# K/V tiles from the second part on, one register load on ScalarE, and VectorE making some of the one-hots in an edge aggregation

**Profiler page.** One profiled execution on the slowest core, in us unless ns is written; L12 is line 12 of the kernel. 1 busy time (PEld: TensorE's weight loads), 2 busy tenths in 40 slices (PEclk: granted clock), 3 DMA queues, 4 the chain that ended last, 5 costly groups with the idle time before them and its releaser, 6 DMA issues. The chain is left out here.

```text
span 1045.0 us, 24268 instructions
## 1 busy us (share of the span) xinstructions
PE 878.9 (84%) x5088; PEld 711.2 (68%) x5089; DVE 576.9 (55%) x1836; ACT 683.7 (65%) x1933; POOL 517.3 (49%) x523
## 2 busy tenths in 40 slices
PE   2956688987999989999899987603999999998795
PEld 1745466865788667777677766503999999998452
DVE  5889957996878866766533345640222222221375
ACT  1728479999888888898898846501555555554442
POOL 1547657737777777772777741776100000000773
PEclk9976889999999999999999995556999999999898
DMA  8533223313333333331336759341222222221353
GB/s 265 193 116 102 77 77 96 93 47 102 103 103 105 104 107 103 107 102 32 107 108 206 224 171 322 139 176 61 72 70 70 70 70 70 70 70 56 111 158 105
DMA packets 74846, 118.63 MB, mean 114 GB/s; under 512 B 12837, under 2 KB 54617, under 8 KB 74745
## 3 DMA queue, kind: packets, MB, share of 16 engines
q0 software_dynamic: 23664, 64.65, 20.6%
q1 hardware_dynamic: 39056, 41.09, 12.0%
q10 hardware_dynamic: 12024, 11.76, 3.4%
HBM read 90.53 MB, written 26.92 MB: 112 GB/s over the span
## 5 line engine op out<-in xcount | busy, mean ns | idle before, releaser
L353 POOL DMA_INDIRECT w_all<-h_table,w_all x393 | 388.6, 989 | 177.0 <-issue 109.7
L888 PE MATMUL bank<-w_all,spread 128*128 x1268 | 325.0, 398 | 34.4 <-ACT spread L425 16.2
L888 PEld LDWEIGHTS bank<-w_all,spread 128*128 128x128 f32 x1268 | 236.7, 195 | 99.3 <-issue 70.8
L425 ACT ACTIVATE spread<-spread,w_all 128x128 f32<-128x128 f32 x634 | 274.5, 480 | 0.9 <-ACT spread L422 0.6
L422 ACT ACTIVATE spread<-node_numbers,w_all 128x128 f32 x634 | 216.6, 389 | 62.0 <-PE bank L888 45.9
L614 DVE TENSOR_TENSOR nodes<-nodes,bank 128x256 f32 x317 | 132.1, 417 | 111.2 <-PE bank L888 88.4
L1443 POOL DMA_INDIRECT w_all<-expert_out,fetch_row x50 | 48.3, 966 | 247.9 <-issue 247.3
L1282 ACT COPY w_now<-w_all 128x1024 f32 x64 | 67.0, 1048 | 126.3 <-PE bank L1349 70.0
L1349 PEld LDWEIGHTS bank<-tile_zT,w_now 128*128 128x128 f32 x1024 | 125.4, 193 | 3.2
L1349 PE MATMUL bank<-tile_zT,w_now 128*128 128x128 f32 x1024 | 125.6, 276 | 0.0
L1365 PE MATMUL bank<-w_all,tile_hT 128*128 x512 | 120.9, 379 | 0.0
(11 more groups left out here) (221 smaller groups left out, 976.5 us busy)
## 6 DMA issues: line engine op xcount, KB each, us to landing
w_all<-in_L_ffn_w_dram SPq DMA_DIRECT2D x32, 512.0 KB, 5.8
tile_z<-routed_z SPq DMA_DIRECT2D x64, 128.0 KB, 2.0
expert_out<-tile_y ACTq DMA_DIRECT2D x64, 128.0 KB, 1.7
h_table<-w_all SPq DMA_DIRECT2D x25, 256.0 KB, 2.1
w_all<-h_table,w_all POOLq DMA_INDIRECT x393
out_dram<-w_all SPq DMA_DIRECT2D x24, 128.0 KB
nodes<-in_x_dram SPq DMA_DIRECT2D x4, 640.0 KB, 16.0
routed_z<-zeros SPq DMA_DIRECT2D x17, 128.0 KB, 1.7
```

Of the source, the lines that this page charges most:

```text
L353: G.indirect_dma_start(m.fetched[:, g_all % RING, h, :], None, m.h_table, bass.IndirectOffsetOnAxis(ap=index[:, k % 2, g, h:h + 1], axis=0 ...
L425: A.activation(to(h), to(h), ACT.Relu, scale=field(2, h), bias=field(1, h)).then_inc(s["spread_made"], 1)
L888: last = T.matmul(pair_tile[J % 3], spread[:, J % RSP, h, :], m.fetched[:, bass.ds(at, 1), h, :].rearrange("p a d -> p (a d)"), start=(h = ...
```

**Starting point.**

| | before |
|---|---|
| median of 3 runs | 1047.18 us (1046.86 to 1049.91) |
| the profiled execution | 1047.0 us, span 1045.0 us |
| TensorE busy | 878.9 us (84%) |
| ScalarE busy | 683.7 us (65%) |
| VectorE busy | 576.9 us (55%) |
| GpSimd busy | 517.3 us (49%) |
| gathers of fetched rows (line 353) | 393, 388.6 us busy, 177.0 us idle before them |
| adds of pairs (line 614), 280 to 320 us of the span | 23 |
| the same, 480 to 520 us | 23 |
| the same, 560 to 600 us | 24 |

**Task.**

```python
xn = _layernorm(x)                                        # 3125 x 256
h = xn @ weight_l
agg = segment_sum(edge_weight[:, None] * h[src], dst)     # 50000 edges (here src and dst as the reference calls edge_col, edge_row)
x = x + agg + bias_l + xn @ weight_r + bias_r + mix(xn)   # mix: k, v = layernormed heads; kv = k^T v / N; (xn wq) kv wo + bo
z = _layernorm(x)
x = x + layernorm(z + top-2 of 16 experts(z))             # 256 -> 512 -> 256, softmax weights
```

**Patch.** The 25 K/V tiles start at the third pair of the second part and come once in eight pairs, before at the third pair of the third part and once in six; the fold goes from pair 252 to pair 248, the mix tiles from 264 to 260, the first load of expert weights from group 22 of the last part to group 18. ScalarE reads its eight group and eight bucket numbers with one register load. From pair 171 on, VectorE makes the second one-hot of each pair with an even number, in one operation (equal, then multiply), and TensorE waits for it on a semaphore of its own.

```diff
@@ -209,11 +209,26 @@
 LATE = 2
 BACK = 8
 SORT_STEPS = 16
-KV_FIRST, KV_EVERY = J0[2] + 2, 6
+KV_FIRST, KV_EVERY = J0[1] + 2, 8
 FOLD = KV_FIRST + KV_EVERY * NT + 2
 MIX_FIRST, MIX_EVERY = FOLD + 12, 2
 W1_FIRST = FOLD - J0[PN - 1] + 14
 assert MIX_FIRST + MIX_EVERY * (NT - 1) + 3 < JT
+
+
+def by_dve(J):
+
+    return J >= J0[PN - 2] and J % 2 == 0
+
+
+def made_by_dve(J):
+
+    return sum(by_dve(q) for q in range(J + 1))
+
+
+def made_by_act(J):
+
+    return 2 * (J + 1) - made_by_dve(J)
 
 
 def halves(k, g):
@@ -278,7 +293,7 @@
         xn = m.fetched[:, 0:3, :, :].rearrange("p a h d -> p (a h) d")
         hs = m.fetched[:, 3:3 + TB, :, :]
 
-        names = ("consts packed numbers edges cleared wl_loaded w_loaded stats var_ready rooted norm_ready xn_ready xt_psum xt_ready h_psum "
+        names = ("dve_spread consts packed numbers edges cleared wl_loaded w_loaded stats var_ready rooted norm_ready xn_ready xt_psum xt_ready h_psum "
                  "h_ready counted summed quad_ready quad_psum tabled shown placed closed table index_ready link act_link "
                  "arrived free paired added spread_made prepared prep_read kv_psum squared reduced kv_rooted kv_ready "
                  "kv_used kv_folded mixed_psum mixed_ready weff_psum weff_ready mix_psum mix_added w1_in")
@@ -399,8 +414,8 @@
             A.copy(wkv[:, 1, :], m.bank[5][:, :]).then_inc(s["prep_read"], 1)
             A.copy(woT[:, :, :], m.bank[7][:, :].rearrange("p (c d) -> p c d", c=DC)).then_inc(s["prep_read"], 1)
 
-            place_of = [act.alloc_register(f"group{u}") for u in range(8)]
-            bucket_of = [act.alloc_register(f"spread_bucket{u}") for u in range(8)]
+            numbers_of = [act.alloc_register(f"{what}{u}") for what in ("spread_bucket", "group") for u in range(8)]
+            bucket_of, place_of = numbers_of[0:8], numbers_of[8:16]
 
             def spread_weights(J):
                 k = max(q for q in range(PN) if J0[q] <= J)
@@ -409,8 +424,7 @@
                     act.wait_ge(s["tabled"], k + 1)
                     act.wait_ge(s["table"], k + 1)
                 if j % 8 == 0:
-                    act.load(place_of, rows[0:1, k, 1, j:j + 8])
-                    act.load(bucket_of, rows[0:1, k, 0, j:j + 8])
+                    act.load(numbers_of, rows[0:1, k, 0:2, j:j + 8])
                 g = act.snap(place_of[j % 8], min_val=G0[k] + 1, max_val=G0[k] + GROUPS[k])
                 g = act.snap(g - (G0[k] + 1), min_val=0, max_val=GROUPS[k] - 1)
                 b = act.snap(bucket_of[j % 8], min_val=0, max_val=NT - 1)
@@ -418,10 +432,11 @@
                 numbers = iota_w[:, :].rearrange("p (b r) -> p b r", b=NT)[:, bass.ds(b, 1), :]
                 field = lambda x, h: fields[:, k % 2, x, h, bass.ds(g, 1)]
                 to = lambda h: spread[:, J % RSP, h:h + 1, :]
-                for h in range(2):
+                own = range(1 if by_dve(J) else 2)
+                for h in own:
                     A.activation(to(h), numbers, ACT.Square, scale=-1.0, bias=field(0, h)).then_inc(s["act_link"], 1)
-                for h in range(2):
-                    act.wait_ge(s["act_link"], 2 * J + h + 1)
+                for h in own:
+                    act.wait_ge(s["act_link"], made_by_act(J) - len(own) + h + 1)
                     A.activation(to(h), to(h), ACT.Relu, scale=field(2, h), bias=field(1, h)).then_inc(s["spread_made"], 1)
 
             def square(i):
@@ -599,6 +614,25 @@
                 c.link(V.tensor_tensor(abs_g.bitcast(I32), high, low, ALU.bitwise_or))
                 V.tensor_scalar(neg_g, abs_g, -1.0, None, ALU.mult).then_inc(s["table"], 1)
 
+            numbers_of = [dve.alloc_register(f"dve_{what}{u}") for what in ("spread_bucket", "group") for u in range(8)]
+
+            def spread_second(J):
+                k = max(q for q in range(PN) if J0[q] <= J)
+                j = J - J0[k]
+                dve.wait_ge(s["tabled"], k + 1)
+                dve.wait_ge(s["table"], k + 1)
+                if j // 8 != spread_loaded[0]:
+                    spread_loaded[0] = j // 8
+                    dve.load(numbers_of, rows[0:1, k, 0:2, j // 8 * 8:j // 8 * 8 + 8])
+                g = dve.snap(numbers_of[8 + j % 8], min_val=G0[k] + 1, max_val=G0[k] + GROUPS[k])
+                g = dve.snap(g - (G0[k] + 1), min_val=0, max_val=GROUPS[k] - 1)
+                b = dve.snap(numbers_of[j % 8], min_val=0, max_val=NT - 1)
+                wait(dve, s["paired"], J - RSP + 1)
+                numbers = iota_w[:, :].rearrange("p (b r) -> p b r", b=NT)[:, bass.ds(b, 1), :]
+                V.tensor_scalar(spread[:, J % RSP, 1:2, :], numbers, fields[:, k % 2, 0, 1, bass.ds(g, 1)],
+                                fields[:, k % 2, 1, 1, bass.ds(g, 1)], ALU.is_equal, ALU.mult).then_inc(s["dve_spread"], 1)
+
+            spread_loaded = [-1]
             mixes = 0
 
             def add(k, j):
@@ -719,6 +753,7 @@
                 pass
             keep_rows(1)
 
+            dve.wait_ge(s["numbers"], 16)
             for k in range(PN):
                 work, pieces, done = window_work(k), work_pieces(k), 0
                 steps = PAIRS[k] - 4 if k else pieces // 2
@@ -727,6 +762,8 @@
                     if J >= LATE:
                         kb = k if j >= LATE else k - 1
                         add(kb, J - LATE - J0[kb])
+                    if J + LEAD < JT and by_dve(J + LEAD):
+                        spread_second(J + LEAD)
                     while done < min(pieces, -(-(j + 1) * pieces // steps)):
                         next(work)
                         done += 1
@@ -882,7 +919,8 @@
                 at = pe.snap((arrivals + (RING - 1)) & (RING - 1), min_val=0, max_val=RING - 1)
 
                 pe.wait_ge(s["arrived"], pe.snap(arrivals & 511, min_val=1, max_val=GT))
-                pe.wait_ge(s["spread_made"], 2 * (J + 1))
+                pe.wait_ge(s["spread_made"], made_by_act(J))
+                wait(pe, s["dve_spread"], made_by_dve(J))
                 wait(pe, s["added"], J - 2)
                 for h in range(2):
                     last = T.matmul(pair_tile[J % 3], spread[:, J % RSP, h, :],
```

**Effect.** The kernel needs nearly the same time, 0.34% more.

The changed kernel takes 1050.88 us (median of 10, 1049.96 to 1053.59), the kernel before 1048.62 us (median of 10, 1046.54 to 1050.36). The ratio estimated from all of these runs is 1.0034, with a 95% interval of 1.0024 to 1.0045; the two medians by themselves give 1.0022. So it is slower by 0.2 to 0.3%; 1038 us was predicted. The profiled execution is the longest of the ten (1053.59 us, span 1051.6 us) and that of before (span 1045.0 us) was 1.6 us under its median, so some 4 of the 6.6 us between the two spans are not the change's.

The account below looks back on a forecast made before the run. The prediction took ScalarE's pairs to bound the kernel, then TensorE's; 6 and some 4 us gained against about 5 lost put the last index 5 to 8 us sooner, the tail adds 2 to 3: 1038 us, between 1029 and 1045.

Parts of the forecast that it names:

- ScalarE sets the pace, 1.54 us a pair, and falls to 1.25: Last two parts: ScalarE's two Squares and two Relus take 1.54 us a pair, falling to about 1.25, no longer the limit.
- TensorE then takes 1.6 us a pair, 6 us sooner in the fourth part, 4 in the third: TensorE becomes the limit at 1.6 us a pair against 1.69, saving 6 us in the fourth part, some 4 in the third.
- About 5 us later in the second part: Second part: it now carries six K/V tiles, which makes it about 5 us later there.
- The last index comes 5 to 8 us sooner: Border before the last part: VectorE's index, for which GpSimd sat idle 18.78 us, comes 5 to 8 us sooner.
- The tail after the last gather: End of the last part: pairs no longer held by ScalarE, giving 2 to 3 us.
- VectorE's halves, 0.2 us every second pair, fit in its idle time: VectorE's added one-hots, about 0.2 us every second pair by estimate, fit in its idle time.
- The rival that the prediction named: VectorE's waits and loads hold TensorE in the last two parts, second part's 5 us stay: 1053 us; slower given 0.09.

**Why the prediction was wrong.**

**The outcome.** The kernel became slower by 0.2 to 0.3% (1050.88 us against 1048.62). Neither half of the change brought a gain: with the K/V tiles put back and all the rest kept the kernel took 1.0005 of the time before, with the K/V tiles alone moved 1.0008, with the tiles moved and no one-hots on VectorE 1.0002. Only both together made the loss.

The main cause that the moved tiles brought no gain is what they did to the second part: they delayed the index with which GpSimd begins the third part from 223.92 to 242.69 us, and from there 196 gathers ran back to back to the last part, so that what the tiles gave back later only took up GpSimd's idle of 18.78 us before the last part, which shrank to 0.92. In the five kernels whose first tile and order of work are those of the change the index came at 240.9 to 243.3 us, in the two with the tiles in the third part at 222.8 and 223.9. In the profile the sum is: 18.8 us later, 5.2 us more for the 196 gathers (256.2 us, before 251.1), 17.9 us less idle; the last part opens 6.1 us later, and VectorE's last add begins 4.9 us later (some of it not the change's, for the execution profiled was the slowest of the ten). The count by pairs says the same of TensorE: 24.9 us lost up to pair 98, 9.8 and 7.4 us won back up to pair 237. Work that is moved on a full engine costs in one place what it gives in the other; the 7.7 us that did not come back are near what pairs 46 to 56 lost (10.9 us) beyond one tile's own 3.3 us, that is, the stall at the first tile and the slow clock behind it; this is an estimate and not shown by itself.

The step from no gain to a loss is VectorE's one-hots, 0.2 to 0.3%; where on the path they cost it is open. And it hangs on the stall: with the first tile four pairs later, and the same one-hots, the kernel took 1045.57 us, 0.9981 of before.

**"ScalarE sets the pace, 1.54 us a pair, and falls to 1.25": wrong.** The prediction added the lengths of the two Squares (0.68 us) and the two Relus (0.86). They overlap. Where ScalarE ran freely in the kernel before, its pairs began 1.36 us apart (timeline of ScalarE):

```profile
178.27 0.68 ACT L422 ACTIVATE spread<-node_numbers,w_all 128x128 f32 x2
178.86 0.86 ACT L425 ACTIVATE spread<-spread,w_all 128x128 f32<-128x128 f32 x2
179.63 0.68 ACT L422 ACTIVATE spread<-node_numbers,w_all 128x128 f32 x2
```

Pairs 98 to 171 came every 1.79 us and pairs 171 to 237 every 1.73 us, so ScalarE had slack before anything was taken from it. The groups of the kernel before from 360 to 470 us, the stretch that the prediction read, have a row that it left out: TensorE's matmuls of the pairs waited for ScalarE's one-hots for 0.5 us in all.

```profile
L888 PE MATMUL bank<-w_all,spread 128*128 x254 | 62.3, 387 | 3.0 <-DVE nodes L614 1.7 <-ACT spread L425 0.5 <-SPq L317 0.4
```

TensorE itself was full: busy for 124.8 us from 252 to 383 us and for 112.0 us from 383 to 498 us, all but 9.2 of these 246 us. With the K/V tiles put back and the relief kept the idle before the last part was 20.80 us, not shorter.

**"TensorE then takes 1.6 us a pair, 6 us sooner in the fourth part, 4 in the third": sizes too small, and of no use.** Pairs 98 to 171 gained 9.8 us, 171 to 237 gained 7.4. This is the work that the K/V tiles took away: a tile costs TensorE 1.9 us of keys and about 1.4 us of accumulation, which the prediction left out (with the accumulation of every tile cut to one matmul the kernel took 1043.06 us).

**"About 5 us later in the second part": the step that failed.** It was 18.8 us at the index and 24.9 us by the end of that part. The prediction counted six tiles there; seven begin, and the keys of six alone, at its own 1.9 us, are 11 us. Two things were not priced. In the second part TensorE and VectorE were already full (before the change busy for 53.3 and 52.1 us of the 54 from 171 to 225 us), with as much to sort for the third part in 50 pairs as later in 69, so that a tile's 3.3 us come on top. And at the first tile VectorE stood 7.53 us before the reduction that sums a tile's squares, because ScalarE had queued the squaring behind six pairs of one-hots; VectorE's adds stood behind that, and TensorE idled 4.5 us and then ran below full clock. Pairs 46 to 56 took 26.0 us, before 15.1. Moving the squaring forward in ScalarE's order moved VectorE's wait to the square root that follows (5.01 us) and made ScalarE itself wait for TensorE at the later tiles: 1201.18 us. The Trainium skill, page "PSUM — Partial Sum Buffer", section "Engine vs sequencer instructions", says that the queues of ScalarE, VectorE and GpSimdE are strictly first in, first out; the trace agrees, with 7.53 us of VectorE before one reduction while adds stood ready behind it.

**"The last index comes 5 to 8 us sooner": wrong, and so was the reasoning.** The last part opened 6.1 us later (499.84 us, before 493.75). It was taken to open with the pairs alone. But GpSimd, which had stood idle there, now had its own gathers to finish: they ended at 498.9 us, and the index came 0.9 us behind them. The prediction had the price of a gather and its 98 gathers of the last part, but did not start the same clock at the third part's index, 196 gathers earlier: from 242.69 us, at the 1.28 us a gather of before, 251 us lead to 494 us, and so at best to the opening of before. The tail after the last gather, 2 to 3 us shorter by the prediction, was 7.3 us in place of 8.4.

**"VectorE's halves, 0.2 us every second pair, fit in its idle time": not so.** One takes 0.35 us, and before every fourth VectorE stood idle, mostly for 1.19 us and 21.65 us in all, where it reads the numbers of eight pairs into registers: a term that the sum put at nothing. The kernel without these one-hots took 1.0002 in place of 1.0034. The rival that the prediction named, VectorE's waits and loads holding TensorE in the last two parts and the second part's delay staying, at 1053 us, came out in its direction, at about half its size. Its second half is shown, at 18.8 us and not 5; its first half, the way by which VectorE's one-hots cost time, is not.

**What to carry to other kernels.**

Work moved from a crowded late stage to a crowded early one delays what the early stage releases; follow the engine that it releases (here GpSimd's gathers, 1.28 us each with no way to catch up) to the end before counting the later gain. The price of an engine's step is the distance from start to start where it runs freely (here 1.36 us), not the sum of lengths (1.54); and before an engine is called the limit, look at how long its consumer waits for it (here 0.5 us in 110). When one engine makes tiles several steps ahead, a side task behind them in its queue waits for as long as the engine is short of that lead: 7.53 us at the first K/V tile, where ScalarE had hardly any, at most 2.3 us at those from 277 to 398 us. All that stands behind the waiter in its own queue pays it.

**What the runs showed of the hardware.**

A TensorE that had run at full clock (1.00, 2.4 GHz) and then stood still for 3.3 to 4.5 us behind the first tile came back slower: four records of a pair took 2.07 us, before 1.02, and the mean granted clock from 182 to 190 us was 0.66 in the changed kernel, 0.84 with the K/V tiles alone, 0.79 with the first tile four pairs later, so part of that stretch was at 1.2 GHz, for a different length each time. In the kernel before, with no such idle in that stretch, it was 1.00.

Gathers are not all alike: in the last part, before and after the change, none of the 98 took over 1.04 us; in the third and fourth parts 27 of 196 did before, up to 1.30 us, and 36 after, up to 1.94 us, and these long ones make most of the 5.2 us in the sum above. The Trainium skill, page "SBUF — State Buffer", section "SBUF: two separate sides", says that GpSimd shares a pair of ports with certain operations of VectorE, and that whichever starts first holds the pair for its whole instruction. That would fit with the last part, in which VectorE sorts nothing, but no run here tested it.
